# A two-layer graph attention kernel: second layer token-major after its softmax, sums from a column of ones, context product moved ahead of the transposes of h

### What does this kernel compute?

```python
# layer 0: 6 heads of 64, scaled dot-product attention masked by the graph, x = layernorm(x + attention(x))
# layer 1: 12 heads of 32
h = jnp.einsum('bnd,ade->bane', feat_in, W)
th = jnp.tanh(h)
attn_src = jnp.einsum('bane,aeo->bano', th, w_src)
attn_dst = jnp.einsum('bane,aeo->bano', th, w_dst)
attn = attn_src + jnp.swapaxes(attn_dst, 2, 3)
attn = jnp.where(attn >= 0, attn, LEAKY_ALPHA * attn)
attn = jnp.where(mask, jnp.float32(-999.0), attn)
attn = jax.nn.softmax(attn, axis=-1)
feat_out = jnp.einsum('banm,bame->bane', attn, h) + b
feat_out = jax.nn.elu(feat_out)                    # heads side by side: 384 features
gate = jax.nn.sigmoid(feat_in @ H_w.T + H_b)
return gate * feat_out + (1.0 - gate) * feat_in    # and x = layernorm(x + this)
```

### What was edited?

The context product of layer 1 now gives tokens on partitions: the transposed probabilities are the stationary operand and h, with a 33rd column of ones per head, the moving one, so that column 32 of the result is the softmax sum. The probabilities are transposed unnormalised; the context is multiplied by the reciprocal of its sum. ELU, gate and the last layer norm work on tokens, so z is not transposed. The bias of the gate enters as one matmul of 33 rows in front of each of its two products, which are now 128 tokens by 384 features. The context product moves from the end of stage 3 to stage 4, between the h product and the transposes of h; what follows ELU moves to a sixth stage (k = 5). A turn of the loop holds four steps, the first seven and last ten steps are written out. The operation orders of ACT, DVE and POOL change too, and the weights of the terms come in one DMA instead of eight.

```diff
-    LAST = 4
+    LAST = 5
+    PHASES = 4
+    E = DH1 + 1
...
-        h = [sb(f"h{i}", [P, G, D]) for i in range(2)]
+        h = [sb(f"h{i}", [P, G, KT, E, HEADS_PER_TILE]) for i in range(PHASES)]
...
             end = CHUNKS - 2
-            rounds = (end - first) // 2
+            rounds = (end - first) // PHASES
...
+                pool.memset(h[i][:, :, :, DH1, :], 1.0).then_inc(s_const, 1)
...
-            def second_probs1(T, par, on):
-                    pool.tensor_tensor(a1_part(1), a1_part(1), stat1(2, 1), ALU.mult).then_inc(s_p1b, 1)
+            def biased(T, par, on):
+                    pool.tensor_tensor(t, t, b1_rep[:, :].unsqueeze(1).broadcast_to([P, G * H1, DH1]), ALU.add).then_inc(s_biased, 1)
...
-            def sum1(T, par, on, part):
-                    dve.tensor_reduce(stat1_out(1, part), a1_part(part), AX.X, ALU.add).then_inc(s_sum1, 1)
-            def recip1(T, par, on, part):
-                    dve.reciprocal(stat1_out(2, part), stat1_out(1, part)).then_inc(s_rec1, 1)
-            def first_probs1(T, par, on):
-                    dve.tensor_tensor(a1_part(0), a1_part(0), stat1(2, 0), ALU.mult).then_inc(s_p1a, 1)
+            def inverse1(T, par, on):
+                    dve.reciprocal(inv1[:, :, :], pair[1][:, :, 0:H1 * E].rearrange("p b (h e) -> p b h e", e=E)[:, :, :, DH1]).then_inc(s_inv1, 1)
+            def averaged(T, par, on, b):
+                    dve.tensor_tensor(heads_of(av[:, b, :]), context1(b)[:, :, 0:DH1],
+                                      inv1[:, b, :].unsqueeze(2).broadcast_to([P, H1, DH1]), ALU.mult).then_inc(s_av, 1)
...
                 if on(4):
-                    flipped(2, lambda i: z[:, i % KT, i // KT * P:(i // KT + 1) * P], G * KT).then_inc(s_zt, 1)
+                    for other in range(2):
+                        for f in range(KT):
+                            for q in range(HEADS_PER_TILE):
+                                head = f * HEADS_PER_TILE + q
+                                for b in range(2):
+                                    t, g = slice(b * N, (b + 1) * N), b ^ other
+                                    mm = pe.matmul(bank[2 + g][t, head * E:(head + 1) * E],
+                                                   p1T[t, g, q % 2, q // 2 * KT + f, :], h[phase][t, g, f, :, q], start=True, stop=True)
+                    mm.then_inc(s_pv1, 1)
...
                 if on(3):
-                    wait_apart(pe, *last(T, on, (s_p1a, 3, 1, 1)), *last(T, on, (s_p1b, 3, 1, 1)),
+                    wait_apart(pe, *last(T, on, (s_exp1, 3, 2, 2)),
...
-                for m in range(KT):
-                        product(bank[1 - m % 2][:, 0:C], weight("hw", slice(m * P, (m + 1) * P)),
-                                tokens(x1h, x1l, slice(0, C))).then_inc(s_gate, 1)
+                    for b in range(2):
+                        o = bank[1 - b][:, 0:D]
+                        pe.matmul(o, ones_rows[:, :], hb_rows[:, :], start=True, stop=False)
+                        product(o, tokens(x1h, x1l, slice(b * P, (b + 1) * P)), weight("hw", slice(0, D)), begun=True).then_inc(s_gate, 1)
-                if on(3):
-                    for f in range(KT):
-                        for g in range(G):
-                            for b in range(2):
-                                t = slice(b * N, (b + 1) * N)
-                                for q in range(HEADS_PER_TILE):
-                                    head = f * HEADS_PER_TILE + q
-                                    mm = pe.matmul(bank[2 + b][q * DH1:(q + 1) * DH1, (2 * f + g) * N:(2 * f + g + 1) * N],
-                                                   h[prev][t, g, head * DH1:(head + 1) * DH1],
-                                                   p1T[t, g, q % 2, q // 2 * KT + f, :], start=True, stop=True)
-                    mm.then_inc(s_pv1, 1)
```

More of the change, by code:

```diff
@@ L70, in graph_attention_pair @@
         ones = sb("ones", [P, P])
-        bq_col, bk_col, bv_col, hb_col = (sb(n, [P, KT]) for n in ("bq_col", "bk_col", "bv_col", "hb_col"))
-        hb_half = sb("hb_half", [P, KT])
-        b1_col, b1_neg, b1_neg1 = (sb(n, [P, 1]) for n in ("b1_col", "b1_neg", "b1_neg1"))
+        bq_col, bk_col, bv_col = (sb(n, [P, KT]) for n in ("bq_col", "bk_col", "bv_col"))
+        hb_in = sb("hb_in", [LOW_ROW + 1, D])
+        hb_rows = sb("hb_rows", [LOW_ROW + 1, D], F32R)
+        ones_rows = sb("ones_rows", [LOW_ROW + 1, P], F32R)
+        b1_rep = sb("b1_rep", [P, DH1])
         bv_rep = sb("bv_rep", [P, KT, P])
@@ L104, in graph_attention_pair @@
         rstd = [sb(f"rstd{i}", [P, G]) for i in range(2)]
-        x1 = sb("x1", [P, G, D])
-        x1T = [sb(f"x1T{i}", [P, KT, C]) for i in range(2)]
+        x1 = [sb(f"x1_{i}", [P, G, D]) for i in range(PHASES)]
+        x1T = sb("x1T", [P, KT, C])
         x1h = sb("x1h", [P, KT, C], F32R)
         x1l = sb("x1l", [P, KT, C], F32R)
-        h = [sb(f"h{i}", [P, G, D]) for i in range(2)]
+        h = [sb(f"h{i}", [P, G, KT, E, HEADS_PER_TILE]) for i in range(PHASES)]
         thT = sb("thT", [P, KT, C])
-        gate = [sb(f"gate{i}", [P, KT, C]) for i in range(2)]
+        gate = sb("gate", [P, PHASES, G, D])
         terms = sb("terms", [P, 2, C], F32R)
@@ L190, in a1_part, with stat1_out, stat1 @@
             return blocks(a1)[:, part * HALF1:(part + 1) * HALF1, :]
[L192 to L196, removed]
+        def stat1_out(part):
+            return st1[:, part * HALF1:(part + 1) * HALF1]
+        def stat1(part):
+            return stat1_out(part).unsqueeze(2).broadcast_to([P, HALF1, N])
         def logits(part):
@@ L251, in steps @@
             first = LAST + 2
-            end = CHUNKS - 1
-            rounds = (end - first) // 2
+            end = CHUNKS - 2
+            rounds = (end - first) // PHASES
             def exists(t):
@@ L257, in steps @@
             for t in range(first):
-                step(t, t % 2, exists(t))
+                step(t, t % PHASES, exists(t))
             with nc.Fori(0, rounds, engines=[eng.engine], hint_back_edge=eng.engine == mybir.EngineType.PE) as i:
[L260 to L263, removed]
+                for phase in range(PHASES):
+                    step(i * PHASES + (first + phase), (first + phase) % PHASES, lambda k: True)
+            for t in range(first + PHASES * rounds, CHUNKS + LAST + 1):
+                step(t, t % PHASES, exists(t))
         block = ctx.enter_context(nc.Block())
@@ L330, in exchange, with step @@
                                  scratch[low, :, 0].rearrange("h u f (b n) -> (u f b) h n", n=N)).then_inc(s_rows, 16)
-            def step(T, par, on):
+            def step(T, phase, on):
+                par = phase % 2
                 if not isinstance(T, int):
-                    for k in (-2, -1, 2, 4):
+                    for k in (-2, -1, 2, 5):
                         sp.compute_val(offset(T, k))
@@ L347, in step @@
                     exchange(T, par, on, 2)
-                if on(4):
-                    i, tok = par, offset(T, 4)
-                    wait(sp, s_res, T, on, 4, 2, 2)
+                if on(5):
+                    i, tok = 1 - par, offset(T, 5)
+                    wait(sp, s_res, T, on, 5, 2, 2)
                     sp.dma_start(out[bass.ds(tok, C), :].rearrange("(g p) n -> p g n", p=P),
@@ L380, in _ @@
             pool.memset(sum_right[:, :, :].bitcast(F32), 0.0).then_inc(s_const, 1)
+            for i in range(PHASES):
+                pool.memset(h[i][:, :, :, DH1, :], 1.0).then_inc(s_const, 1)
             pool.wait_ge(s_const, MEMSETS)
@@ L420, in biased_x @@
                         pool.wait_ge(s_prep, BIAS0_READY)
-                    wait(pool, s_y, T, on, 2, 2, 2)
+                    wait(pool, s_x1, T, on, 2, 2, 2)
                     pool.tensor_tensor(xb[par][:, :, :], xtok[par][:, :, :],
@@ L434, in x1_low @@
                     wait(pool, s_x1t_sb, T, on, 2, 2, 2)
-                    wait(pool, s_gate, T, on, 3, 3, 3)
-                    pool.tensor_tensor(x1l[:, :, :], x1T[par][:, :, :], x1h[:, :, :].bitcast(F32), ALU.subtract).then_inc(s_x1l, 1)
+                    wait(pool, s_gate, T, on, 3, 2, 2)
+                    pool.tensor_tensor(x1l[:, :, :], x1T[:, :, :], x1h[:, :, :].bitcast(F32), ALU.subtract).then_inc(s_x1l, 1)
             def sub1(T, par, on, part):
@@ L440, in sub1 @@
                     wait(pool, s_max1, T, on, 3, 2, part + 1)
[L441 to L446 removed]
+                    pool.tensor_tensor(a1_part(part), a1_part(part), stat1(part), ALU.subtract).then_inc(s_sub1, 1)
@@ L448, in z_inverse_std @@
+            def biased(T, par, on):
+                if on(4):
+                    wait(pool, s_av, T, on, 4, 2, 2)
+                    t = av[:, :, :].rearrange("p b (h e) -> p (b h) e", e=DH1)
+                    pool.tensor_tensor(t, t, b1_rep[:, :].unsqueeze(1).broadcast_to([P, G * H1, DH1]), ALU.add).then_inc(s_biased, 1)
             def z_inverse_std(T, par, on):
-                if on(4):
```

(165 more changed lines are left out.)

186 lines of the change are left out of this document (74 added, 112 removed).

### What did one profiled run look like?

The page is one execution under the profiler, slowest core; times in us unless marked ns, Lnnn a source line. Parts: engine busy times, 40 slices in busy tenths (PEclk is TensorE's granted clock), DMA queues, the critical chain, the costliest instruction groups (busy, mean ns, idle before and its releaser), DMA issues. The chain is left out here.

```text
span 960.2 us, 33474 instructions
## 1 busy us (share of the span) xinstructions
PE 879.2 (92%) x13094; PEld 803.6 (84%) x13094; DVE 728.1 (76%) x1229; ACT 620.7 (65%) x1256; POOL 523.4 (55%) x467
## 2 busy tenths in 40 slices
PE   4899999999999999999999999999999999995541
PEld 4788998989989998989999898998999899995441
DVE  2546877887988788789888887798878878886653
ACT  3445777676667776766677766676777676665442
POOL 4335555566565655665655556656565566554321
PEclk9999999999999999999999999999999999997775
DMA  7201122211111121101111111101111110000000
GB/s 208 87 22 39 42 60 58 58 57 28 32 53 56 56 56 56 55 26 33 53 56 56 56 56 56 33 27 52 56 56 56 56 56 21 25 20 22 24 22 33
DMA packets 51614, 47.40 MB, mean 49 GB/s; under 512 B 18800, under 2 KB 51440, under 8 KB 51568
## 3 DMA queue, kind: packets, MB, share of 16 engines
q1 hardware_dynamic: 51568, 46.76, 16.8%
HBM read 32.58 MB, written 14.16 MB: 49 GB/s over the span
## 5 line engine op out<-in xcount | busy, mean ns | idle before, releaser
L441 POOL TENSOR_TENSOR a<-a,st 128x768 f32<-128x768 f32 x64 | 114.3, 1785 | 209.0 <-DVE st L759 209.0
L781 DVE SCALAR_TENSOR_TENSOR u<-el,b_neg,pair 128x384 f32<-128x384 f32 x64 | 36.4, 611 | 93.3 <-ACT el L598 93.3
L877 PE MATMUL pair<-xh,wq_hi 128*128 128x256 f32 x288 | 88.0, 306 | 20.4 <-POOL xl L403 12.9
L503 ACT ACTIVATE qT<-pair,bq_col 128x256 f32<-128x256 f32 x96 | 45.6, 475 | 71.4 <-PE pair L879 71.4
L877 PE MATMUL pair<-x1h,hw_hi 128*128 128x256 f32 x288 | 83.0, 288 | 0.1
L877 PEld LDWEIGHTS pair<-xh,wq_hi 128*128 128x128 f32 x288 | 54.8, 190 | 31.9 <-issue 30.4
L878 PE MATMUL pair<-xl,wq_hi 128*128 128x256 f32 x288 | 81.2, 282 | 0.0
L879 PE MATMUL pair<-xh,wq_lo 128*128 128x256 f32 x288 | 81.2, 282 | 0.0
L877 PE MATMUL pair<-xh,wk_hi 128*128 128x256 f32 x288 | 81.0, 281 | 0.0
L878 PE MATMUL pair<-xl,wk_hi 128*128 128x256 f32 x288 | 80.8, 280 | 0.0
L879 PE MATMUL pair<-xh,wk_lo 128*128 128x256 f32 x288 | 80.8, 280 | 0.0
(11 more groups left out here) (128 smaller groups left out, 3092.6 us busy)
## 6 DMA issues: line engine op xcount, KB each, us to landing
xt<-x_feat SPq DMA_DIRECT2D x32, 384.0 KB, 3.5
xtok<-x_tok SPq DMA_DIRECT2D x32, 384.0 KB, 3.2
out<-res SPq DMA_DIRECT2D x32, 384.0 KB, 2.5
terms_scratch<-terms SPq DMA_DIRECT2D x96, 16.0 KB
adj<-adj_heads SPq DMA_DIRECT2D x32, 32.0 KB, 3.1
adj<-adj_nodes SPq DMA_DIRECT2D x64, 16.0 KB, 2.6
sum_left<-terms_scratch SPq DMA_DIRECT2D x64, 12.0 KB
sum_right<-terms_scratch SPq DMA_DIRECT2D x32, 24.0 KB
```

The lines of the kernel that those rows point to most:

```text
L441: pool.tensor_tensor(a1_part(part), a1_part(part), stat1(0, part), ALU.subtract).then_inc(s_sub1, 1)
L503: act.activation(qT[:, m, :], bank[1 - m % 2][:, 0:C], ACT.Identity, bias=bq_col[:, m:m + 1]).then_inc(s_qk_sb, 1)
L781: dve.scalar_tensor_tensor(tokens_of(u, g), tokens_of(el, g), b1_neg1[:, :], six(bank[2 + g]), ALU.add, ALU.max).then_inc(s_u1, 1)
L877: pe.matmul(out_ap, lh, rh, start=(k == 0), stop=False)
```

### What were the times without the change?

| what | value |
|---|---|
| time, median of 3 runs | 962.53 us (961.96 to 963.67) |
| profiled execution: its time, its span | 962.95 us, 960.2 us |
| PE busy | 879.2 us, 92% |
| PE weight loads (PEld) busy | 803.6 us, 84% |
| VectorE (DVE) busy | 728.1 us, 76% |
| ScalarE (ACT) busy | 620.7 us, 65% |
| GpSimd (POOL) busy | 523.4 us, 55% |
| PE busy, tenths in 40 slices of 24 us | 4899999999999999999999999999999999995541 |
| granted PE clock in those slices, tenths | 9999999999999999999999999999999999997775 |

### What was expected?

PE was taken to bound the loop, other engines mattering only at the end. About 0.3 us more a step gave 9 us over 31 steps: 962.5 + 9 - 12 (end) - 2 (turns), about 957 us, between 942 and 984.

### What happened to the run time?

The edit cost 4.8% of the run time.

The kernel after takes 1009.93 us (median; 1006.3 to 1010.12) beside 962.68 us before: a ratio of 1.0481, 95% interval 1.0456 to 1.0507. It is slower by 47 us, outside the predicted range.

The account below looks back on a forecast made before the run.

Parts of the forecast that it names:

- The step that failed: New context product in the loop: a round shrinks with its columns, 64 to 33, from 78 to 40 ns; product 1.9 us.
- The count of 48 rounds: New context product: 96 passes with only two of four 64x64 quadrants working at a time, 48 rounds in all.
- The rival that the prediction named: Context product: 64-column weight load sets the round, 62 to 78 ns; product 3.0 to 3.7 us, about 995 us; slower 0.37.
- The gate: Gate in each step: 20 matmuls of 384 columns for 27 of 256, a ninth more columns, 0.36 us added to 3.27.
- The transposes of z: In each step on PE: they go, 0.70 us from their start to that of h's transposes.
- two changes of operation that go: In each step on PE: they go with the old context product, some 0.2 us by estimate.
- Fewer turns of the loop: Over the loop: fewer turns give a little back, 2 us in the sum.
- The end: Last three softmaxes: 3 to 5 us less each, some 12 us together, as softmax work and an ELU chain leave the wait.

### Why was the prediction wrong?

**The main cause.** The context product grew from 1.10 to 3.11 us in each full step, in a loop in which PE was already busy nearly all the time. It grew because its 96 passes (each float32 matmul runs as two) use two of PE's four 64x64 quadrants, where the old form kept all row and column tiles in work. With the same passes spread over four quadrants (two graph blocks of the output swapped) the product took 1.64 us and the kernel 963.5 us, equal to the 962.7 before: that one property carries 46 of the 47 us. With one quadrant in use at a time the product took 5.97 us where it had the full clock almost to its end. So a pass held its quadrant for about 62 ns with one, two or four quadrants in turn, and the number of quadrants set the product's length. (A round, below, is one pass in each quadrant in use.)

**The step that failed.** The prediction took the scores product, 12 rounds on four quadrants, as 78 ns a round for 64 columns, and reckoned that a round shrinks with its columns, so 40 ns for 33 and 1.9 us for the product. The count of 48 rounds was right; the shrinking was not. The product ran at 65 ns a round with 33 columns. With 17 columns it took 2.91 us, and with 33 read without a stride also 2.91: 61 ns in both. The scores' own rounds, read from start to start (0.75 us for 12) as the other terms were, are 62 ns with 64 columns; the 0.93 us behind the 78 included the end of passes still in flight. So between 17 and 64 columns a round on 64x64 quadrants costs nearly the same, 61 to 68 ns with the start and end of its product spread over it, and the number of rounds sets the length. The Trainium skill ("TensorEngine Tiling (Array Packing)", Instruction Overhead) has a rule of this kind: a matmul with a free dimension of 1 has the latency of one with 60. The trace agrees in kind, with the figures just given.

**The rival that the prediction named** priced the product at 3.0 to 3.7 us and the time at 995 us, the nearest to what came, but for another reason: that the load of 64 weight columns sets the round. With 32 weight columns the product took 3.39 us, not less: its rounds stayed at 62 ns, and changes of tile width at the last head added 0.36 us, so the load's width isn't what holds it. What inside PE makes a small pass last about 60 ns is open.

**The gate** was to grow by a ninth, 0.36 us, by its columns. Transposes of the probabilities and gate together grew by 0.80. Leaving out the two matmuls that add the gate's bias took 0.79 us off the step and 18 us off the kernel: a matmul of 33 rows and 384 columns stands 0.35 us ahead of the next, twice the 0.17 between the full ones around it. The other 18 matmuls move as many columns as the 27 before (6912), so the whole 0.36 was the price put on these two, and they cost twice that.

**What was right.** The transposes of z gave back 0.70 us a step. The rest of the step got 0.20 us shorter, as much as the estimate for two changes of operation that go, though no run ties the two together. Fewer turns of the loop were put at 2 us; 4.4 us of issue waits in 12 turns went. The end was put 12 us shorter: the last chunk's logits reach the transposes of their probabilities in 10.5 us instead of 17.1, and from the third last product of the logit terms to the end, the four-quadrant kernel takes 89.1 us where the kernel before takes 98.7. With two quadrants it is 95.0, only 3.7 less, because the last context products are longer there too: the very last, at half the clock, takes 5.3 us instead of 2.8.

**The sum as measured.** From the first product of the logit terms to the third last, 29 steps take 843.7 us instead of 792.7, which is 51 more; up to there the start adds 0.5, and the end gives back 3.7. Together that is the 47.8 by which the profiled span grew. Of the 53 us between the forecast of 957 and the 1010 measured, some 35 are the product, 1.2 us more than forecast in each of 29 steps, 13 the gate (0.44 us a step), and 8 an end that gave back 3.7 us instead of 12; the turns of the loop gave 2 more than forecast.

### What carries over to other kernels?

Before a small matmul is turned round, count its passes for each tile of the array, not its columns: turning it so that contraction and output lie on the same half leaves two quadrants idle, and no shorter moving operand makes up for it. Here half the quadrants nearly doubled the product (1.64 to 3.11 us), and half the columns took 0.20 us off it. Where PE is the limit, as here, work taken from the other engines buys little but a shorter end, and a matmul that only adds a bias can cost more than its columns say: two of them cost 0.79 us a step.

### What did the runs show of the hardware?

- Float32 passes in one 64x64 quadrant followed one another, start to start at the full clock, at 62 to 63 ns with one, two or four quadrants in turn (33 columns at a stride of four elements), at 58 ns without the stride, with 17 columns, and in the scores with 64; at half the clock at 107 ns. Averaged over a whole product, its start and end included, that is 65 ns a round with two quadrants and 68 with four.
- Tiles 32 columns wide on the same two halves kept 62 ns a round. Changing from 32 to 64 columns and back made five rounds of the product take 79 to 173 ns, 0.36 us more in all.
- The granted clock can fall with PE busy throughout. In the one-quadrant run it went from 1.00 to 0.51 (from 2.4 to 1.2 GHz) three microseconds into 96 small passes on a single quadrant, and the wf product behind it went on at 0.50; in another step of that run it stayed at 1.00 almost to the end of the product (0.96 on the mean). With 17 moving columns on two quadrants it fell behind the product in some steps (0.72 over the six microseconds around and behind the end of the one shown), at 1.5 us for each such step. With 33 columns on two quadrants the loop kept 1.00.
- Reading the moving operand at a stride of 16 bytes cost 0.20 us in 96 passes of 33 columns.
